# Attention scores from two float32r parts in four 32-partition quadrants, row maxima added by a second product

**Profile.** How to read it: one execution, slowest core, us unless ns; L and a number is a source line. 1 busy time by engine, 2 the same in 40 slices (tenths; PEclk the granted TensorE clock), 3 DMA queues, 4 the chain that set the end, 5 groups by cost and what they waited for, 6 DMA issues and landing times.

```text
span 623.9 us, 12254 instructions
## 1 busy us (share of the span) xinstructions
PE 544.2 (87%) x3353; PEld 255.5 (41%) x3354; DVE 455.1 (73%) x1069; ACT 398.0 (64%) x662; POOL 262.7 (42%) x534
## 2 busy tenths in 40 slices
PE   3458999959999999999999999999999943999960
PEld 1212223323434344343434334433333233999950
DVE  8568887938788878878887887888786143777750
ACT  2302677737877786777678677767667812788850
POOL 6300322223555436455633644522240433277774
PEclk9855999979999999999999999999999965999995
DMA  6313113831131113112211411131110003121200
GB/s 158 81 57 106 45 52 104 252 105 50 46 90 58 46 41 115 53 49 67 80 42 39 116 54 52 53 98 41 43 55 2 0 18 86 37 70 56 63 35 15
DMA packets 32495, 40.96 MB, mean 66 GB/s; under 512 B 6158, under 2 KB 24769, under 8 KB 32460
## 3 DMA queue, kind: packets, MB, share of 16 engines
q1 hardware_dynamic: 29612, 36.05, 19.1%
q0 software_dynamic: 2272, 4.24, 2.0%
q10 hardware_dynamic: 576, 0.27, 0.1%
HBM read 28.64 MB, written 11.51 MB: 64 GB/s over the span
## 4 chain that ended last, share of the span: by engine, by line
PE 69%; DMA 7%; DVE 7%; issue 6%; POOL 5%; SPq 3%; ACT 2%; POOLq 0%; DVEq 0%; ACTq 0%
PE ps L1224 19%; PE ps L1205 19%; PE ps L1212 16%; DVE negm L709 3%; DMA out<-oT,out_number 2%; PE ps L1242 2%; PE ps L1462 2%; PE ps L1301 2%; PE ps L1231 1%; PE ps L1471 1%; POOL out L613 1%; PE ps L1272 1%; DMA ks<-k_parts 1%; DMA k_parts<-parts 1%; POOL frstd L601 1%
## 5 line engine op out<-in xcount | busy, mean ns | idle before, releaser
L709 DVE TENSOR_REDUCE negm<-ps 128x1 f32<-128x512 f32 x480 | 315.0, 688 | 75.8 <-PE ps L1205 74.1
L1026 ACT ACTIVATE probs<-ps 128x1024 f32<-128x1024 f32 x256 | 252.2, 1021 | 116.5 <-PE ps L1212 115.6
L1205 PE MATMUL ps<-ks,qs 96*128 96x512 bf16 x480 | 184.5, 389 | 12.7 <-DMA qs<-mrow 7.1
L1212 PE MATMUL ps<-qs,ks 96*128 96x512 bf16 x512 | 154.3, 385 | 0.2
L1224 PE MATMUL ps<-probs,vs 128*32 128x512 f32 x1024 | 137.3, 608 | 0.2 <-ACT probs L1026 0.2
L1205 PEld LDWEIGHTS ps<-ks,qs 96*128 96x128 bf16 x480 | 46.2, 98 | 169.7 <-DVE negm L709 141.4
L507 POOL CAST negm_p<-negm 128x16 bf16<-128x16 f32 x32 | 6.2, 195 | 148.1 <-DVE negm L709 121.8
L1212 PEld LDWEIGHTS ps<-qs,ks 96*128 96x128 bf16 x512 | 49.7, 99 | 44.9 <-ACT probs L1026 5.0
L1136 ACT ACTIVATE rest<-ps,probs 128x128 f32<-128x128 f32 x156 | 44.9, 381 | 12.5 <-PE ps L1462 12.3
L613 POOL DMA_INDIRECT out<-oT,out_number x36 | 37.2, 1033 | 15.6 <-issue 11.1
L1462 PE MATMUL ps<-rest,probs 128*128 128x128 f32 x312 | 42.8, 282 | 0.3 <-issue 0.3
(11 more groups left out here) (177 smaller groups left out, 610.9 us busy)
## 6 DMA issues: line engine op xcount, KB each, us to landing
qs<-q_parts SPq DMA_DIRECT2D x96, 96.0 KB
ks<-k_parts SPq DMA_DIRECT2D x32, 288.0 KB
q_parts<-parts SPq DMA_DIRECT2D x32, 96.0 KB, 2.3
k_parts<-parts SPq DMA_DIRECT2D x32, 96.0 KB, 2.4
probs<-routed SPq DMA_DIRECT2D x39, 65.0 KB, 1.8
x_sb<-z SPq DMA_DIRECT2D x8, 256.0 KB, 5.4
w_sb<-w SPq DMA_DIRECT2D x1, 2048.0 KB, 9.6
qs<-mrow SPq DMA_DIRECT2D x96, 4.0 KB
```

The source lines that it names most:

```text
L709: V.tensor_reduce(negm[:, par, qb, j:j + 1], ps[:, 4 + qb % 2, :], AX.X, ALU.max, negate=True)\
L1026: A.activation(probs[:, k:k + 2, :], ps[:, 2 * jp:2 * jp + 2, :], ACT.Exp, scale=SCALE)\
L1205: T.matmul(ps[:, 4 + qb % 2, :], qs[:, g, j, P * qb:P * (qb + 1)], ks[:, g, j, :], start=True, stop=True).then_inc(sm["max_ok"], 1)
L1212: last = T.matmul(ps[:, j, :], ks[:, g, j, P * kc:P * (kc + 1)], qs[:, g, j, :], start=True, stop=True)
```

**Old kernel.**

| what | before |
|---|---|
| median of 3 runs | 627.52 us |
| lowest and highest run | 624.21 and 627.69 us |
| span of the profiled execution | 623.9 us |
| busy: TensorE (PE) | 544.2 us, 87% |
| busy: VectorE (DVE) | 455.1 us, 73% |
| busy: ScalarE (ACT) | 398.0 us, 64% |
| busy: GpSimd (POOL) | 262.7 us, 42% |
| chain that ended last | PE 69%, DMA 7%, DVE 7% |
| mean granted TensorE clock | 0.932 of full speed |

**Reference program.**

```python
zn   = layernorm(z) * ln_w + ln_b
q, k, v = split(zn @ W_qkv + b_qkv)              # 16 heads of 8 channels each
attn = softmax(q @ k.T / sqrt(8))                # 512 x 512 for each head and sequence
msa  = z + (attn @ v) @ W_proj + b_proj
x    = layernorm(z + msa)
# top-1 of 8 experts, 128 -> 512 -> 128, exact gelu, weighted by the gate
x    = layernorm(x + weight * (gelu(x @ w1[e] + b1[e]) @ w2[e] + b2[e]))
```

**Change tried.** Q and K are split into two float32r parts (the high part as it is rounded when written, and the rest). For each head the four products of parts are stacked in four blocks of 8 partitions, so that a head takes 32 partitions and the four heads of a group fill the four quadrants of the 128 partitions. The parts are stored to DRAM twice each, in the order in which they are loaded. The score product has 32 rows instead of 96 and float32r operands instead of bfloat16. The row maxima no longer stand in the operand: the transposed maxima lie in `mrow` in each head's own quadrant, and a second, bfloat16 product of ones and `mrow` accumulates into the same bank. The order of the maximum tiles is turned so that the heads of a step follow each other and lie in other quadrants than the scores next to them. The DMAs of zeros, ones and maxima fall away, as do the middle part and the ScalarE copies that made the parts of later sequences; GpSimd makes those.

```diff
-ROWS = PARTS * PARTS * DH
-KROWS = 96
+BLOCKS = HW // DH
+HI_AT = ((0, 2), (0, 3))
+LO_AT = ((1, 3), (1, 2))
+AHEAD = (2, 3, 0, 1)
...
-        qs = sb("qs", [KROWS, NG, GRP, S], BF16)
-        ks = sb("ks", [KROWS, NG, GRP, S], BF16)
+        qs = sb("qs", [P, NG, S], F32R)
+        ks = sb("ks", [P, NG, S], F32R)
...
-        mrow = sb("mrow", [PARTS * GRP, S], BF16)
+        mrow = sb("mrow", [P, 2, S], BF16)
...
+            def store_parts(b, par, signal):
+                for part, at in ((0, HI_AT), (1, LO_AT)):
+                    for side, to in ((0, q_rows), (1, k_rows)):
...
+                        for k in at[side]:
+                            sp.dma_start(to[bass.ds(b, 1), :, k].rearrange("o h d n -> (o h) d n"),
+                                         parts[:, par, side, part].bitcast(F32)).then_inc(signal, 16)
             def load(b, g):
-                for t in range(PARTS):
-                    r = slice(t * PARTS * DH, (t + 1) * PARTS * DH)
-                    sp.dma_start(qs[r, g].rearrange("r j n -> r (j n)"),
-                                 q_parts[bass.ds(b, 1), g, t].rearrange("o (d j) n -> o d (j n)", d=DH)
-                                 .to_broadcast([PARTS, DH, GRP * S])).then_inc(loaded[g], 16)
-                sp.dma_start(ks[0:ROWS, g].rearrange("r j n -> r (j n)"),
...
+                for rows_, frm in ((qs, q_rows), (ks, k_rows)):
+                    sp.dma_start(rows_[:, g, :].bitcast(F32), frm[bass.ds(b, 1), GRP * g:GRP * (g + 1)]
+                                 .rearrange("o j k d n -> (o j k d) n")).then_inc(loaded[g], 16)
-            def mrow_out(v, g):
-                sp.wait_ge(sm["mrow_ok"], v + 1)
-                for a in range(PARTS):
-                    sp.dma_start(qs[ROWS + a:ROWS + a + 1, g, :, :], mrow[GRP * a:GRP * (a + 1), :])\
-                      .then_inc(mrow_in[g], 16)
...
+            def head(j):
+                return slice(HW * j, HW * (j + 1))
-            def maximum_scores(v, g, j, qb):
-                n = GRP * QB * v + QB * j + qb
+            def maximum_scores(v, g, qb, k):
+                n = GRP * QB * v + GRP * qb + k
+                r = head(AHEAD[k])
                 if not (isinstance(n, int) and n < 2):
                     pe.wait_ge(sm["max_used"], n - 1)
-                T.matmul(ps[:, 4 + qb % 2, :], qs[:, g, j, P * qb:P * (qb + 1)], ks[:, g, j, :],
+                T.matmul(ps[:, 4 + k % 2, :], qs[r, g, P * qb:P * (qb + 1)], ks[r, g, :],
                          start=True, stop=True).then_inc(sm["max_ok"], 1)
-            def scores(s, g, kc, j):
-                n = 2 * QB * s + 2 * kc + j // 2
-                if j % 2 == 0 and not (isinstance(n, int) and n < 2):
+            def scores(s, g, kc, pair):
+                n = 2 * QB * s + 2 * kc + pair
+                if not (isinstance(n, int) and n < 2):
                     pe.wait_ge(sm["exp_ok"], n - 1)
-                last = T.matmul(ps[:, j, :], ks[:, g, j, P * kc:P * (kc + 1)], qs[:, g, j, :],
-                                start=True, stop=True)
-                if j % 2:
-                    last.then_inc(sm["pair_ok"], 1)
+                two = (2 * pair, 2 * pair + 1)
+                for j in two:
+                    T.matmul(ps[:, j, :], ks[head(j), g, P * kc:P * (kc + 1)], qs[head(j), g, :],
+                             start=True, stop=False)
+                for j in two:
+                    last = T.matmul(ps[:, j, :], ones_b[head(j), :], mrow[head(j), g % 2, :],
+                                    start=False, stop=True)
+                last.then_inc(sm["pair_ok"], 1)
...
                     for kc in range(QB):
                         ahead(kc, 0)
                         scores(s, g, kc, 0)
+                        ahead(kc, 1)
                         scores(s, g, kc, 1)
-                        ahead(kc, 1)
-                        scores(s, g, kc, 2)
-                        scores(s, g, kc, 3)
                         ahead(kc, 2)
                         before_pv(b, g, kc, first, last, later)
```

More of the change, by code:

```diff
@@ L22 @@
 F32 = mybir.dt.float32
+F32R = mybir.dt.float32r
 BF16 = mybir.dt.bfloat16
@@ L80, in sem @@
             return ctx.enter_context(nc.semaphore(name))
-        q_parts = nc.dram_tensor("q_parts", (B, NG, PARTS, GRP * DH, S), BF16).ap()
-        k_parts = nc.dram_tensor("k_parts", (B, NG, PARTS, GRP * DH, S), BF16).ap()
+        q_rows = nc.dram_tensor("q_rows", (B, NG * GRP, BLOCKS, DH, S), F32).ap()
+        k_rows = nc.dram_tensor("k_rows", (B, NG * GRP, BLOCKS, DH, S), F32).ap()
         routed = nc.dram_tensor("routed", (E * CAP, ROW), F32).ap()
@@ L119, in build @@
         rest = sb("rest", [P, 2, 2, S])
-        parts = sb("parts", [P, 2, 2, PARTS, S], BF16)
-        qs = sb("qs", [KROWS, NG, GRP, S], BF16)
-        ks = sb("ks", [KROWS, NG, GRP, S], BF16)
+        parts = sb("parts", [P, 2, 2, 2, S], F32R)
+        qs = sb("qs", [P, NG, S], F32R)
+        ks = sb("ks", [P, NG, S], F32R)
         vs = sb("vs", [P, NG, QB, GRP, HW])
@@ L127, in build @@
         negm_r = sb("negm_r", [P, QB, GRP])
-        negm_p = sb("negm_p", [P, QB, PARTS, GRP], BF16)
-        mrow = sb("mrow", [PARTS * GRP, S], BF16)
+        negm_p = sb("negm_p", [P, QB, GRP, HW], BF16)
+        mrow = sb("mrow", [P, 2, S], BF16)
         probs = sb("probs", [P, 2 * GRP, S])
@@ L185, in build @@
         MISC = 7
-        names = """consts consts2 cleared qk_weights weights moe_weights ident_ok stat_link stat_ok ve_ok rstd_ok ones_in first_out
-            bv_ok
+        names = """consts2 cleared qk_weights weights moe_weights ident_ok stat_link stat_ok ve_ok rstd_ok bv_ok
             bias_ok bias_added max_ok max_used nm_link nm_ok mT_ok mrow_ok pair_ok exp_ok vs_ok pv_ok pv_copied
@@ L196, in build @@
             numbers_ok route_link table_ok routed_out
-            later_zn later_twice later_zb later_zT later_znT later_q later_k later_qk_copied later_hi later_rest
-            later_mid later_lo later_v
+            later_zn later_twice later_zb later_zT later_znT later_q later_k later_qk_copied later_hi later_lo later_v
             chosen_ok xT_ok xTc_ok mm1_ok gelu_ok mm2_ok yb_ok res_ok number_ok fstat_ok
@@ L203, in build @@
         pr = {n: [sem(f"{n}{k}") for k in range(2)] for n in
-              "zn_ok zT_ok znT_ok q_ok k_ok v_ok hi_ok rest_ok mid_ok lo_ok v_all_ok".split()}
+              "zn_ok zT_ok znT_ok q_ok k_ok v_ok hi_ok lo_ok v_all_ok".split()}
         z_in = [sem(f"z_in{b}") for b in range(B)]
@@ L207, in build @@
         loaded = [sem(f"unit_loaded{g}") for g in range(NG)]
-        mrow_in = [sem(f"mrow_in{g}") for g in range(NG)]
         parts_out = [sem(f"parts_out{k}") for k in range(2)]
         stored = [sem(f"stored{h}") for h in range(2)]
[L211 to L214, removed]
+        LOAD = 16 * 2
+        STORE = 16 * 2 * BLOCKS
         QK_WEIGHTS, WEIGHTS, MOE_WEIGHTS = 16 * 4, 16 * 6, 16 * 4
@@ L281, in _ @@
                 load_z(b)
[L283 to L291, removed]
@@ L319, in _ @@
[L319 to L331, removed]
+            def store_parts(b, par, signal):
+                for part, at in ((0, HI_AT), (1, LO_AT)):
+                    for side, to in ((0, q_rows), (1, k_rows)):
+                        if isinstance(b, int) and b < 2:
+                            sp.wait_ge(pr[("hi_ok", "lo_ok")[part]][par], side + 1)
+                        for k in at[side]:
+                            sp.dma_start(to[bass.ds(b, 1), :, k].rearrange("o h d n -> (o h) d n"),
+                                         parts[:, par, side, part].bitcast(F32)).then_inc(signal, 16)
@@ L333, in slots @@
+            def load(b, g):
+                for rows_, frm in ((qs, q_rows), (ks, k_rows)):
+                    sp.dma_start(rows_[:, g, :].bitcast(F32), frm[bass.ds(b, 1), GRP * g:GRP * (g + 1)]
+                                 .rearrange("o j k d n -> (o j k d) n")).then_inc(loaded[g], 16)
+            store_parts(0, 0, parts_out[0])
+            sp.wait_ge(parts_out[0], STORE)
+            for g in range(NG - 1):
+                load(0, g)
+            store_parts(1, 1, parts_out[1])
             def slots(b, first, last, later, stored):
@@ L336, in slots @@
                     if not (last and g > 0):
+                        if g == 1 and not first:
+                            sp.wait_ge(parts_out[0], STORE * (b + 1))
                         if not (first and g == 0):
                             sp.wait_ge(sm["pair_ok"], 2 * QB * s)
[L339 to L344, removed]
+                        if g == 1 or not first:
+                            sp.wait_ge(parts_out[1], STORE)
                         load(b + (g + 3) // NG, (g + 3) % NG)
-                    if not (last and g == NG - 1):
-                        mrow_out(s + 1, (g + 1) % NG)
                     if g == 0 and stored:
                         sp.wait_ge(sm["later_lo"], 2 * b)
```

(93 more changed lines are left out.)

28 lines of the change are left out of this document (2 added, 26 removed).

**Forecast.** VectorE, with 2.85 us of work, was to bound a step of 3.07 us instead of TensorE's 3.41; 0.34 us over 120 steps gives 41 us, so 627.5 - 41 - 3 = 583 us, range 562 to 630.

**Outcome.** Change in run time: +5.4%.

The changed kernel takes 660.26 us (median of four runs, 656.40 to 669.29) against 626.99 us before: 1.054 times as long, interval 1.049 to 1.059. That is 33 us slower. One of the four runs, 669.29 us, had a lower clock (0.914) than the others, and the ratio leaves it out. The profiled execution took 659.08 us, with a span of 657.2 us.

What follows compares the result with a forecast made beforehand.

Steps and rivals of the forecast that it cites:

- Two more maximum tiles 0.45 us: In each step of four, TensorE's two further maximum tiles, as single-pass float32r, were to take 0.45 us.
- The part of a step up to its third maximum tile: Twice a maximum tile beside two scores, 0.35 us with weight loads, plus a pair of maxima products, 0.25 us.
- its own worst case of 3.3 us a step: TensorE's step: 1.65 us of scores and maxima, plus V and the rest, 3.3 us at worst, 2.9 us where they overlap.
- V and the rest: In each attention step, products with V of 1.07 us and about 0.6 us of projection, transposes and gate.
- TensorE no longer bounds the step alone, VectorE does: In the attention step, VectorE's 2.85 us of work, 2.75 us of it four reductions, bounds; step put at 3.07 us.
- Two gains: Outside the step's products: ScalarE part copies and maxima DMA gone, start a few us shorter, larger stores taking some back; 3 us.
- The way to the other side: Float32r products do not overlap or run at float32's pace: 100 us more, about 730 us, or 640; slower given 0.17.

**Why the prediction was wrong.**

**Main cause.** The change is 33 us slower because a 32-row float32r product that does not stand beside others of other quadrants costs more than the bfloat16 product of 96 rows in its place. TensorE starts the next product after 0.43 us. Before, it was 0.22 us where a product of full height or another of 96 rows followed, and 0.31 us in front of the products with V. The third and the fourth maximum tile of nearly every step stand so. At full clock they hold TensorE 0.82 us together instead of 0.54 us, 0.28 us of the 0.42 us by which the step grew. With all maximum tiles made in bfloat16, everything else of the change kept, the kernel took 626.97 us instead of 660.26 us, level with the 626.99 us of before.

**What the time is made of.** Where a product of full height follows, 0.10 of the 0.21 us comes with float32r: in bfloat16 the lone tile takes 0.33 us. Its weight load takes 181 to 185 ns instead of 92, and seems to lie open in front of the product; that is an inference from spacings and load times, since the trace doesn't record what TensorE waits for inside itself. The other 0.11 us is the shape: in the kernel before, with only the maximum tiles cut to 32 rows and still in bfloat16, such a tile took 0.32 us instead of 0.22, and the kernel 723.82 us. What costs there is a neighbour of another shape: two 32-row tiles one behind the other start 0.23 us apart in that kernel, and the kernel before paid the same in front of the products with V. Why the change of shape costs 0.1 us stays open. The Trainium skill, "TensorE: Matmul & The Clock Gate", section "The mechanism", says in one line that weight loads overlap running products only where their row groups differ (elsewhere in the section it also names a load into a background buffer). This case's trace does not agree with that line: products of 96 rows one after the other, with 98 ns loads on the same rows, start 0.22 us apart. The section "LDWEIGHTS (loading the stationary operand)" of the same page of the Trainium skill has a load depend on its columns, not its rows; the trace agrees for bfloat16 (98 ns with 96 rows, 92 with 32) and shows twice that for float32r.

**"Two more maximum tiles 0.45 us" was the step that failed most.** The prediction took a float32r tile at one pass to cost 0.22 us wherever it stood. A lone one held TensorE 0.43 us, and the two took 0.82 us a step on average (in a few steps the fourth stands beside the first of the next step): 0.37 us over the sum, 44 us over 120 steps.

**The part of a step up to its third maximum tile was put at 1.20 us (twice 0.35 and 0.25 us) and took 1.34.** It was 1.35 us before, so the overlap gained nothing there. That row tiles run side by side was right: four float32r products start within 0.02 us of each other, and all ten products of the part are issued in 0.58 us. But the third tile starts only 1.28 us after the first, because two maximum tiles made at one time fill both banks, and VectorE needs 0.70 us to empty the first. The overlap was thus turned into a wait of 0.30 us. The four added products are free in it: taken twice as often, the time was 660.87 us, and with them left out the step took 3.84 us at full clock, as with them. Moving work into that wait, with the maxima in bfloat16, gave 3 us more (623.79 us).

**From its own worst case of 3.3 us a step the prediction went down to 3.07.** It counted on overlap in V and the rest, and on VectorE, with 2.85 us of work, to set the step instead. No run shows such overlap: V and the rest took 1.67 us, as much as in that sum, and the step 3.84 us. The rest was longer than before besides, 0.67 us instead of 0.53, since its unchanged products now stand beside 32-row tiles. The projection between two such tiles holds TensorE 0.42 us instead of 0.23. The kernel before with its maximum tiles cut to 32 rows shows the same, 0.43 us.

**"TensorE no longer bounds the step alone, VectorE does" was wrong.** VectorE is busy 74.08 of 100 us, less than the 83.40 of before, and its waits for tiles grew. It bounds only the pair part, through the two banks.

**Two gains were undervalued.** The prediction gave about 3 us for the start, the part copies and the DMA of maxima together. The loop starts 9.7 us earlier (46.0 against 55.7 us). And in the kernel before TensorE waited 7.1 us, once, for a DMA of maxima that the change removes. A step longer by 0.42 us would be 50 us over 120 steps; the wait that is gone makes a loop 42.2 us longer of it, and the earlier start a kernel 33 us slower.

**The way to the other side** that the prediction named, no overlap or the pace of float32, is not what happened: overlap was there, and once its weights are in, a float32r product is recorded with the same 0.39 us as a bfloat16 one. It lost on the tiles with nothing to overlap with.

**What to carry to other kernels.**

In this kernel small row tiles could pay only where they stood next to each other in different quadrants; a small product alone between full ones cost more than the full-height product it replaced, and so did its neighbours. Before giving a product another shape or type, look at what stands next to it in the engine's order and read the spacing of starts, not the duration. Where faster products fill the same number of banks, their speed turns into a wait for whoever empties them, so count banks and the reader's time first.

**What the hardware showed unexpectedly.**

TensorE's clock fell when work was taken away. Without the product of ones and maxima, the clock of the profiled run was at its lower level, 1.2 GHz, from 27 to 105 us and in most of the stretch from 146 to 361 us; the mean was 0.705, and the kernel took 799 to 890 us. Before it fell at 146 us, TensorE had been busy 35.17 of 40 us at full clock; the changed kernel was busy 37.40 of the 40 us from 76 on and kept its clock. With the third tile of each step moved, the clock fell at 191 us, after 9.86 busy us of the 10 from 180 on, and again at 385 us, each time for 34 us. So the busy time of the page doesn't show the fall coming. The kernel before with 32-row maximum tiles had the lower level until 136 us, where the kernel before, with 96 rows, left it at 65 us. The product of ones and maxima taken twice gave runs within 2.1 us of each other at clocks of 0.937 to 0.942. No run varied one thing alone to find out what decides, and why one of two runs of the same kernel keeps its clock and the other loses it stays open. Where a page of the profile shows the clock dropping, a comparison of two kernels is one of clocks as much as of work; stretches at full clock can still be compared.
